# Spreading band tiles over each half of an attention kernel, with near search pieces taken by VectorE from PSUM

**Trace summary.** The page is one execution under the profiler, slowest core; times in us unless marked ns, Lnnn a source line. Parts: engine busy times, 40 slices in busy tenths (PEclk is TensorE's granted clock), DMA queues, the critical chain, the costliest instruction groups (busy, mean ns, idle before and its releaser), DMA issues. The chain is left out here.

```text
span 2091.3 us, 49202 instructions
## 1 busy us (share of the span) xinstructions
PE 1876.0 (90%) x18871; PEld 1173.9 (56%) x18934; DVE 1773.7 (85%) x2390; ACT 1760.1 (84%) x3459; POOL 285.7 (14%) x272
## 2 busy tenths in 40 slices
PE   3685999999989999999989999999989999999986
PEld 2451556555656655565656565555656565665663
DVE  7775889898988889898989888898989898888975
ACT  1366989898989999898989899998989899999961
POOL 4430011111110001111111101011111111000111
PEclk9998999999999999999999999999999999999998
DMA  6373001010112101010113000010112010010000
GB/s 210 111 217 123 29 5 33 7 33 7 33 30 77 36 2 34 5 33 7 33 42 93 7 7 32 3 34 5 33 56 80 7 33 7 7 33 2 5 3 34
DMA packets 49051, 82.93 MB, mean 40 GB/s; under 512 B 6848, under 2 KB 28608, under 8 KB 48816
## 3 DMA queue, kind: packets, MB, share of 16 engines
q1 hardware_dynamic: 48816, 79.78, 12.3%
HBM read 61.17 MB, written 18.59 MB: 38 GB/s over the span
## 5 line engine op out<-in xcount | busy, mean ns | idle before, releaser
L1032 ACT ACTIVATE prob<-s_ps 128x512 f32<-128x512 f32 x1632 | 1073.0, 663 | 142.9 <-DVE s_ps L1124 98.2
L1135 DVE TENSOR_TENSOR prob_lo<-prob 128x1024 bf16<-128x1024 f32 (+1 forms) x816 | 927.4, 1138 | 214.5 <-ACT prob L1032 196.6
L1019 ACT ACTIVATE seen<-a_ps 128x512 bf16<-128x512 f32 (+1 forms) x1536 | 971.5, 663 | 20.6 <-PE a_ps L924 12.8
L969 PE MATMUL o_ps<-values,prob 128*128 128x129 f16 x6528 | 748.8, 222 | 47.4 <-ACT o_sb L1038 34.3
L971 PE MATMUL o_ps<-values,prob_lo 128*128 128x65 f16 x6528 | 714.0, 194 | 0.0
L969 PEld LDWEIGHTS o_ps<-values,prob 128*128 128x128 bf16 x6528 | 602.5, 98 | 196.8 <-DVE prob_lo L1135 40.4
L971 PEld LDWEIGHTS o_ps<-values,prob_lo 128*128 128x128 bf16 x6528 | 588.1, 99 | 142.6 <-issue 4.3
L950 PE MATMUL s_ps<-q_hihi,k_hilo 128*128 128x512 f16 x1632 | 623.6, 382 | 24.8 <-ACT prob L1032 24.5
L951 PE MATMUL s_ps<-q_low,k_high 128*128 128x512 f16 x1632 | 622.2, 381 | 0.0
L924 PE MATMUL a_ps<-k_seek,q_seek 128*128 128x512 f16 (+1 forms) x1664 | 552.6, 376 | 54.7 <-ACT q_low L1022 27.2
L1075 DVE TENSOR_TENSOR best<-best,seen 128x1024 bf16<-128x1024 bf16 (+1 forms) x768 | 517.3, 674 | 16.9 <-ACT seen L1019 11.7
(11 more groups left out here) (122 smaller groups left out, 627.4 us busy)
## 6 DMA issues: line engine op xcount, KB each, us to landing
table<-bias_scr SPq DMA_DIRECT2D x16, 896.0 KB, 6.5
table_b<-bias_b_scr SPq DMA_DIRECT2D x16, 448.0 KB, 4.5
v_scr<-vst SPq DMA_DIRECT2D x13, 516.0 KB, 5.0
values<-v_scr SPq DMA_DIRECT2D x24, 258.0 KB, 2.7
k_scr<-parts SPq DMA_DIRECT2D x12, 512.0 KB, 3.7
k_hilo<-k_scr SPq DMA_DIRECT2D x48, 128.0 KB, 3.0
q_scr<-parts SPq DMA_DIRECT2D x8, 512.0 KB, 3.6
q_hihi<-q_scr SPq DMA_DIRECT2D x64, 64.0 KB, 2.3
```

The source lines that it names most:

```text
L969: pe.matmul(acc, prob_hi[:, buf(h, s), rows, 1], values[:, t, :], start=(t == 0 and r % 2 == 0), stop=False, skip_group_check=True)
L1019: act.activation(to, a_ps[:, bank(u, i), 0:w], ACT.Copy).then_inc(s_copy, 1)
L1032: act.activation(prob[:, buf(h, s), :], s_ps[:, s % S_BUFS, :], ACT.Exp, scale=1.0 / SCALE).then_inc(s_exp, 1)
L1135: dve.tensor_tensor(prob_lo[:, bufs, :], prob[:, bufs, :], prob_hi[:, bufs, :, 1], ALU.subtract).then_inc(s_lo, 1)
```

**Timings so far.**

- median of 3 runs: 2091.46 us (2088.53 to 2095.53)
- the profiled execution, its span: 2093.28 us, 2091.3 us
- PE busy: 1876.0 us, 90%
- DVE busy: 1773.7 us, 85%
- ACT busy: 1760.1 us, 84%
- POOL busy: 285.7 us, 14%
- granted clock of TensorE, mean: 0.977

**Reference program.**

```python
scores = jnp.einsum('bhqd,bhkd->bhqk', Q, K) * scale
rel = jnp.clip(jnp.abs(jnp.arange(Mq)[:, None] - jnp.arange(Nk)[None, :]), 0, MAX_REL - 1)   # MAX_REL 384
scores = scores + rel_pos_bias[:, rel][None]
attn = jax.nn.softmax(jnp.where(m, scores, -1e9), axis=-1)
out = jnp.einsum('bhqk,bhkd->bhqd', attn, V)
...
x = x + out @ Wo
x = x + tanh(layernorm(x) @ W0 @ W1 @ W2 + bias)
```

**Change tried.** The tiles of a half get a new order: every fourth or fifth place holds a band tile, the far tiles fill the others. The search pieces get a new order in the same way: a near piece stands in each step that also has a band tile. For a near piece TensorE makes no bias matmul and ScalarE no copy; VectorE reads it from PSUM, adds the bias and takes the maximum of each row in one instruction. GpSimd forms one low part beside each band tile (17 of a head's 102 in place of 9). TensorE's pairing of steps is gone, and so is the bf16 table with its loads.

```diff
+BAND_PLACES = ((4, 8, 12, 16, 20, 24, 28, 32, 36, 40), (5, 10, 15, 20, 25, 30, 35))
+def tiles_of(u):
+
+    near = iter(BAND[u][BAND_TURN[u]:] + BAND[u][:BAND_TURN[u]])
+    last = BAND[u][-1]
+    far = iter([t for t in [*range(last, TILES), *range(last)] if t not in BAND[u]])
+    places = BAND_PLACES[u][:len(BAND[u])]
+    return [next(near) if place in places else next(far) for place in range(TILES)]
...
+NEAR_JS = ((4, 7, 10, 16, 21, 26, 31, 36, 41, 46), (15, 19, 23, 27, 31, 35, 39))
+DOUBLE_J = 25
+def seek_order(u):
...
+    order, at = [], {}
+    for j in range(TILES):
+        for _ in range(2 if j == DOUBLE_J else 1):
+            at.setdefault(j, []).append(len(order))
+            order.append((near if j in NEAR_JS[u] else far).pop(0))
...
-POOL_STEPS = [0, 2, 4, 6, 8, 50, 52, 54, 56]
+BAND_STEPS = [u * TILES + place for u in range(HALVES) for place in range(TILES) if IN_BAND[u][place]]
+POOL_AT = {s: (s - 2) // 2 * 2 for s in BAND_STEPS if s >= 2}
+POOL_STEPS = list(POOL_AT.values())
...
 TensorE, seek:
-                    mm = pe.matmul(a_out, q_seek[:, u, r * P:(r + 1) * P], k_seek[:, c * PIECE:c * PIECE + w],
-                                   start=True, stop=not near)
-                    if near:
...
-                        mm = pe.matmul(a_out, ident_h[:, :], table_b[:, h % 2, first:first + w], start=False, stop=True)
-                    mm.then_inc(s_seek, 1)
+                    pe.matmul(a_ps[:, bank(u, i), 0:w], q_seek[:, u, r * P:(r + 1) * P],
+                              k_seek[:, c * PIECE:c * PIECE + w], start=True, stop=True).then_inc(s_seek, 1)
 ScalarE, seek:
+                    if i in NEAR[u]:
+                        continue
 VectorE:
+            def take_near(h, u, i):
...
+                dve.wait_ge(s_seek, unit(h, u) * SEEKS + i + 1)
+                dve.tensor_tensor_reduce(near_sum[:, place % 2, :], a_ps[:, bank(u, i), :],
+                                         bias_of(h, c * PIECE + u * UNIT + r * P, PIECE), 1.0, LEAST, ALU.add, ALU.max,
+                                         near_top[:, u, r, c:c + 1]).then_inc(s_near, 1)
...
             def slot(h, s, more):
-                if s + LAG < STEPS or more:
-                    front(*ahead(h, s))
+                within = s + LAG < STEPS or more
+                if within:
+                    near_bias(*ahead(h, s))
+                for search in searched(h, s, more):
+                    seek_near(*search)
+                if within:
+                    h2, x = ahead(h, s)
+                    if x == 0:
+                        low_parts(h2 - 1, STEPS)
+                    low_parts(h2, x)
...
                 for search in searched(h, s, more):
-                    seek(*search)
+                    seek_far(*search)
```

More of the change, by code:

```diff
@@ L103 @@
 BAND_PER_HEAD = sum(map(len, BAND))
[L106 to L110, removed]
+BAND_PLACES = ((4, 8, 12, 16, 20, 24, 28, 32, 36, 40), (5, 10, 15, 20, 25, 30, 35))
+BAND_TURN = (BAND[0].index(LOAD_TILES), 0)
@@ new lines, in tiles_of @@
+def tiles_of(u):
[4 more added lines that the diff above has]
+    return [next(near) if place in places else next(far) for place in range(TILES)]
+TILE_AT = [tiles_of(u) for u in range(HALVES)]
+assert all(sorted(tiles) == list(range(TILES)) for tiles in TILE_AT)
+IN_BAND = [[t in BAND[u] for t in TILE_AT[u]] for u in range(HALVES)]
@@ new lines @@
+KEYS_USED = [max(place for place, t in enumerate(TILE_AT[1]) if t // LOAD_TILES == c) + 1 for c in range(LOADS)]
+KEYS_ORDER = sorted(range(LOADS), key=KEYS_USED.__getitem__)
+KEYS_FIRST = {min(place for place, t in enumerate(TILE_AT[0]) if t // LOAD_TILES == c): c for c in range(LOADS)}
+NEAR_JS = ((4, 7, 10, 16, 21, 26, 31, 36, 41, 46), (15, 19, 23, 27, 31, 35, 39))
+DOUBLE_J = 25
+def seek_order(u):
+    far = [(r, c) for c in [*range(FIRST_PIECE, PIECES), *range(FIRST_PIECE)] for r in range(BLOCKS)
+           if not near_piece(u, r, c)]
+    odd = [(r, c) for r, c in far if (r ^ 1, c) not in far]
+    far = [piece for piece in far if piece not in odd]
+    far = far[:BLOCKS] + odd + far[BLOCKS:]
+    near = [(r, c) for c in range(FIRST_PIECE) for r in range(BLOCKS) if near_piece(u, r, c)]
+    order, at = [], {}
[3 more added lines that the diff above has]
+            order.append((near if j in NEAR_JS[u] else far).pop(0))
+    assert not near and not far
+    return order, at
@@ new lines, with joined @@
+SEEK = [seek_order(u) for u in range(HALVES)]
+ORDER = [order for order, _ in SEEK]
+SEEK_AT = [at for _, at in SEEK]
+FAR = [[i for i, (r, c) in enumerate(ORDER[u]) if not near_piece(u, r, c)] for u in range(HALVES)]
+NEAR = [[i for i, (r, c) in enumerate(ORDER[u]) if near_piece(u, r, c)] for u in range(HALVES)]
+FAR_PER_HEAD, NEAR_PER_HEAD = sum(map(len, FAR)), sum(map(len, NEAR))
+def joined(u):
+    far, joins = FAR[u][BLOCKS:], []
+    while far:
+        n = 2 if len(far) > 1 and ORDER[u][far[0]][0] < ORDER[u][far[1]][0] and piece_width(
+            ORDER[u][far[0]][1]) == piece_width(ORDER[u][far[1]][1]) else 1
+        joins.append(far[:n])
+        far = far[n:]
+    return joins
@@ L111 @@
+JOINED = [joined(u) for u in range(HALVES)]
+JOINS_PER_HEAD = sum(map(len, JOINED))
+assert all([ORDER[u][i] for i in FAR[u][:BLOCKS]] == [(r, FIRST_PIECE) for r in range(BLOCKS)] for u in range(HALVES))
+LOAD_ORDER = list(dict.fromkeys(c // 2 for _, c in ORDER[0]))
+LOAD_USED = {l: max(i for i, (_, c) in enumerate(ORDER[1]) if c // 2 == l) + 1 for l in LOAD_ORDER}
+RELOAD_ORDER = sorted(LOAD_ORDER, key=LOAD_USED.__getitem__)
 TABLE = max([t * P + u * UNIT + UNIT for u in range(HALVES) for t in BAND[u]]
-            + [ORDER[i][1] * PIECE + ORDER[i][0] * P + u * UNIT + PIECE for u in range(HALVES) for i in NEAR[u]])
+            + [ORDER[u][i][1] * PIECE + ORDER[u][i][0] * P + u * UNIT + PIECE for u in range(HALVES) for i in NEAR[u]])
@@ L116 @@
 SHIFT = 17
 JOIN_LAG = 3
[L118 to L132, removed]
+NEAR_LAG = 0
 FOLDS = 3
@@ L147 @@
 LOW_DVE = [f for f, n in LOW if f not in POOL_STEPS]
[L151 to L155, removed]
+LOW_AT, POOL_AFTER = {}, {}
 for _f, _n in LOW:
     if _f not in POOL_STEPS:
[L158 to L162, removed]
+        LOW_AT.setdefault(_f + _n, []).append(_f)
+for _s, _f in POOL_AT.items():
+    POOL_AFTER[_f] = max((f for f, n in LOW if f not in POOL_STEPS and f + n < _s), default=None)
 def attention(nc, ins, out):
@@ L770, in half_of @@
         def half_of(s):
[L771 removed]
+            u, place = divmod(s, TILES)
+            return u, place, TILE_AT[u][place]
         def ahead(h, s):
@@ L784, in read, with join_of, joins_before @@
         def read(eng, h, u, i):
-            eng.wait_ge(s_copy, unit(h, u) * SEEKS + i + 1)
+            if i in NEAR[u]:
+                eng.wait_ge(s_near, h * NEAR_PER_HEAD + u * len(NEAR[0]) + NEAR[u].index(i) + 1)
+            else:
+                eng.wait_ge(s_copy, h * FAR_PER_HEAD + u * len(FAR[0]) + FAR[u].index(i) + 1)
         def bank(u, i):
             return (i if i < ROW_PLACE[u] else i + 1) % A_BUFS
-        def pair_of(i):
-            pair, place = divmod(i // 2, PIECES)
-            return pair * (PIECES - 1) + place - 1
+        def join_of(u, i):
+            return next((k, pieces) for k, pieces in enumerate(JOINED[u]) if i in pieces)
+        def joins_before(h, u):
+            return h * JOINS_PER_HEAD + u * len(JOINED[0])
         block = ctx.enter_context(nc.Block())
@@ L805, in load_seek_keys @@
                     if searched is not None:
-                        used = max(i for i, k in enumerate(PIECE_ORDER) if k // 2 == c) + 1
-                        sp.wait_ge(s_seek, searched + 2 * used)
+                        sp.wait_ge(s_seek, searched + LOAD_USED[c])
                     keys.load_seek(sp, scr, g, c)
             def load_keys(g, before):
-                for c in range(LOADS):
+                for c in KEYS_FIRST.values() if before is None else KEYS_ORDER:
                     lo, hi = c * LOAD_TILES, min((c + 1) * LOAD_TILES, TILES)
                     if before is not None:
-                        sp.wait_ge(s_sc, before + hi)
-                    if before is not None:
+                        sp.wait_ge(s_sc, before + KEYS_USED[c])
                         keys.load_scores(sp, scr, g, c)
-                    if before is not None:
-                        sp.wait_ge(s_pv, before + hi)
+                        sp.wait_ge(s_pv, before + KEYS_USED[c])
                     sp.dma_start(values[:, lo:hi, :],
@@ L905, in seek @@
                 for i in SEEK_AT[u].get(j, []):
-                    r, c = ORDER[i]
+                    r, c = ORDER[u][i]
                     if i == 0:
                         pe.wait_ge(s_qs[u], (h + 1) * 16)
-                    if u == 0 and i < 2 * PIECES and i % 2 == 0 and c // 2 not in {
-                            k // 2 for k in PIECE_ORDER[:i // 2]}:
+                    if u == 0 and c // 2 not in {k // 2 for _, k in ORDER[0][:i]}:
```

(129 more changed lines are left out.)

63 lines of the change are left out of this document (29 added, 34 removed).

**Estimate beforehand.** TensorE was taken to bound the kernel, with VectorE level after the change at 434 to 435 us; at 95% busy the stretch takes 457 us, minus 23 over 480, minus 89 over 1632 steps: 2005 us, between 1955 and 2060.

**Outcome.** Faster: a run takes 7.8% less time than it did.

The kernel after takes 1929.34 us (1927.89 to 1930.74, 4 runs) against 2092.35 us before: a ratio of 0.9222, 95% interval 0.9204 to 0.9239.

The account below looks back on a forecast made before the run.

Parts of the forecast that it names:

- TensorE bounds the kernel: 900 to 1380 us before: TensorE busy 450.2 of 480 us, ScalarE 434.9 and VectorE 421.2, so TensorE bounds, others close.
- the bias matmuls by half of their 379 ns record: Taking 71 bias matmuls off TensorE saves about 15 us of the 480, since matmul records overlap; TensorE goes to 435 us.
- terms for VectorE: In 424 steps: 71 near pieces plus 53 us, joins minus 24, low parts to GpSimd minus 17; about 434 us.
- both engines at 95% busy: TensorE and VectorE, 434 to 435 us each, hand work to each other and leave gaps; the stretch takes 457 us.
- The waits before: In the 480 us, ScalarE waits 27.4 us for bias adds; TensorE waits 16 us at turns between halves.
- The way to the other side: Near piece 1.0 us, GpSimd slowing VectorE's low parts, band steps stalling TensorE: stretch 485 us or more, kernel 2110; slower 0.09.

**Why the prediction was wrong.**

**The main cause.** The change took 163 us off 2092. About 58 us are TensorE work that is gone, 272 bias matmuls of 512 columns. The rest, over 100 us, is waiting of TensorE that is gone, and it all comes back when the spread order alone is undone: with the tiles in the order of their keys, and TensorE's work unchanged, the kernel took 2032.9 us against 1929.3. In that order VectorE is busy 21.15 of the 21.4 us at the start of a head and sets the pace there, while it has 1.7 of 16.6 us free in the stretch behind; spread, both VectorE and TensorE are busy for 17.4 of the 17.5 us of the same 17 steps. The share of the spread order depends on where the near pieces are: with them back on TensorE and ScalarE it was worth only 46 us, 2017.5 against 2063.5. With both parts undone 29 us of the gain are left, about half of them the clock (below).

**What held.** The forecast said that TensorE bounds the kernel, and it still does: 58 us of matmuls added to it cost 53 us. The forecast priced the bias matmuls by half of their 379 ns record, 15 us in 480, or 58 us in all. It priced the near piece on VectorE at 750 ns and it took 682 + 81. Its terms for VectorE (plus 53, minus 24, minus 17, so plus 12 us of records in 424 steps) came out within 2 us: the records before add up to 451 us, and those after, scaled by 424/439 steps, to 461.

**The step that failed: both engines at 95% busy.** The forecast put VectorE and TensorE at 434 to 435 us for 424 steps, 480 us long before, and said that two such engines do not run gapless, so the stretch takes 457 us. It took 450 x 424/439 = 434.6 us. The difference of 22 us, over the kernel's 1632 steps, is 86 us, more than the 76 us by which the total was missed. TensorE ran at 98% and VectorE at 96%. About 14 of the 22 us are this share. The other 8 are TensorE's busy time, forecast 435 us, measured 442 x 424/439 = 427: it fell by 23 us where the bias matmuls were priced at 15. The 95% was read from the best 20 us of VectorE in a schedule whose waits came from crowding, and was carried over to a schedule without it.

**The waits before were also read too small.** TensorE's busy time left 30 us of 480 free, 7.2 us a head. Step by step, against the 0.997 us that an unheld step with one piece takes in the trace, it waited about 10 us a head. Records of its matmuls are longer than their turns (221 ns for 129 columns, which take 54 ns at 2.4 GHz), and short waits hide beneath them. The Trainium skill, "Perfetto Trace Analysis", Identifying the Most-Contended Engine, says that the matmuls' busy time is a poor measure of how near the engine is to its limit. This trace agrees: 94% busy, while some 9% of each head was waiting.

**The clock was put at nothing.** In the kernel before, TensorE's granted clock fell from 2.4 to 1.2 GHz for 3.45 us ten times in the middle 14 heads of the profiled execution, mostly at the turn between two halves. Before the one at 966.4 us TensorE had been busy for 3.73 of 6.4 us. A fall counts as busy time and takes 1.7 us of work away. The kernel after has two falls in as many heads. So about 14 of the 163 us are clock, and in the 424 steps of the forecast, with four falls before and one after, about 5 of the 8 us that TensorE's busy time was put too high.

**VectorE's busy time was put 17 us too high.** Forecast 434 us for 424 steps, measured 432 x 424/439 = 417. The records' sum was right, but records of instructions that follow each other closely overlap: by (451 - 421) / 552 = 53 ns each before, and by (477 - 432) / 677 = 67 ns after. Adding whole records to a busy time overstates it, the more so the fewer gaps are left. The Trainium skill, "Perfetto Trace Analysis", Optimizing Scalar/DVE Operations, says that part of a profiled instruction's fixed cost, about 60 ns for an operand in SBUF and 125 ns in PSUM, overlaps with the next one; the 53 to 67 ns here agree with the lower figure.

**The way to the other side did not come.** It was a near piece of 1.0 us, low parts on GpSimd that slow VectorE's, and band steps that stall TensorE. The near piece took 0.76 us, and ScalarE's waits for the bias adds shrank from 32 of up to 1.3 us to 57 of up to 0.7. GpSimd does slow VectorE, but little of it happens in this schedule: in a stretch of 450 us, 20 of VectorE's single low parts (128x512) overlap an instruction of GpSimd and take 868 to 1251 ns, the other 53 take 684, so it costs 5.8 us; no double one overlaps. GpSimd's part is needed: with all low parts on VectorE the kernel took 2009.1 us, VectorE 98.5% busy.

**The parts are worth more together.** Moving the near pieces to VectorE paid 31 us with the tiles in key order (2063.5 to 2032.9), where VectorE was crowded, and 88 with them spread (2017.5 to 1929.3). TensorE's pairing of steps played no part: leaving it out of the kernel before gave 2089.05 us. The last 29 us, from 2063.5 to 2092, come from the rest of the change; about 14 of them are the falls of the clock, ten before and two without, and the others were not taken apart.

**What to carry to other kernels.**

Where a kind of step is heavy on one engine and rare, look at that engine's busy time inside the crowd and outside it, not at its mean: if it is full in one and has room in the other, interleaving the heavy steps with light ones can give back the waits of everyone behind it (here 104 us of 2033). Count waits against the length of an unheld step, not against busy time, and look at the granted clock of each stretch. Spread before shortening the bound engine's work, or with it: here the same move of work paid 31 us where another engine was crowded and 88 where it was not.

**What the runs showed that was not expected.**

Two engines that hand work to each other each step, with three banks between them, can both be busy over 99% of a stretch: 17.41 and 17.45 of 17.5 us.

**What GpSimd lengthens on VectorE, and what not.** A single low part on VectorE, 128x512, took 732 ns in the mean before, 764 after, and 864 ns with the tiles back in key order, although its work is the same in all three; the double ones stayed at 1219 to 1223. The row of that last kernel, by line and form from 900 to 1380 us:

```profile
L1179 DVE TENSOR_TENSOR prob_lo<-prob 128x512 bf16<-128x512 f32 x73 | 63.1, 864 | 6.4 <-ACT prob L1053 6.4
```

The mean is made of two kinds. In order of time, from the kernel after (start, length in us):

```profile
841.90 0.69 DVE L1178 TENSOR_TENSOR prob_lo<-prob 128x512 bf16<-128x512 f32 x1
...
844.98 0.75 DVE L1167 SCALAR_TENSOR_TENSOR s_ps<-table,keep,s_ps 128x512 f32<-128x512 f32 x1
845.64 0.68 DVE L1087 CUSTOM_DVE_ANT_0 near_sum<-a_ps,table 128x512 bf16<-128x512 f32 x1
846.25 0.95 DVE L1178 TENSOR_TENSOR prob_lo<-prob 128x512 bf16<-128x512 f32 x1
```

and GpSimd beside them:

```profile
844.54 1.42 POOL L1233 TENSOR_TENSOR prob_lo<-prob 128x512 bf16<-128x512 f32 x1 [3.42 <-DVE prob_lo L1178]
845.92 0.73 POOL L1221 TENSOR_TENSOR attn<-o_sb 128x256 f32<-128x256 f32 x1
846.62 0.65 POOL L1223 TENSOR_TENSOR den<-o_sb,v_scale 128x4 f32<-128x4 f32 x1
```

The low part at 841.90 has nothing of GpSimd beside it and takes 0.69 us; the one at 846.25 runs beside GpSimd's work and takes 0.95. Over 900 to 1350 us all 53 single low parts that overlap nothing of GpSimd take 677 to 690 ns, and all 20 that do take 868 to 1251. The bias adds and the near pieces, which read one operand from PSUM, are not lengthened: 271 of the 272 bias adds of the kernel after overlap a low part of GpSimd, and they take 739 to 757 ns, against 743 to 756 alone with the tiles in key order. Nor are VectorE's joins in that kernel: 140 of them overlap a low part of GpSimd and keep 674 to 686 ns. So the place of GpSimd's low part matters: beside a bias add it costs VectorE nothing, beside a low part of VectorE it does. With both parts undone GpSimd's parts stay at the steps that they have in the kernel after and collide most, 8.6 us of lengthened instructions a head against 1.5 in the kernel after. How much of the times of the runs is due to that was not tried.
